# Attention and FFN on eight cores: one order of work for all engines laid out anew, with four equal loop passes

### Which function is being tuned?

```python
def layernorm(x): return (x - mean(x)) / sqrt(var(x) + 1e-5)

# x: 64 x 128 x 512, ctx: 64 x 128 x 256, 32 heads of 16
q = (layernorm(x) @ Wq).reshape(b, n, 32, 16)
k, v = split(ctx @ Wkv, 2)                       # each to 32 heads of 16
q, k = apply_axial_rope(q, pos), apply_axial_rope(k, pos)
logits = einsum('bqhd,bkhd->bhqk', q, k) * 16 ** -0.5
attn = einsum('bhqk,bkhd->bqhd', softmax(logits), v)
x = x + attn.reshape(b, n, 512) @ Wout + bout

# weights of 4 bits with one scale per 128 inputs; I = 1408
gate_up = einsum('bsh,oh->bso', layernorm(x), dequant_fp4(gate_up_packed, gate_up_scales))
h = silu(gate_up[..., :I]) * gate_up[..., I:]
y = einsum('bsi,hi->bsh', h, dequant_fp4(down_packed, down_scales))
x = x + y / sqrt(mean(y * y) + 1e-6)
```

### Which lines change?

The work is the same; the order of the calls is new in the prologue, the loop and the end, on all engines. The loop still has four passes, but its boundary and its content are laid out anew. The high and the low rows of a stack are issued by calls of their own (`spread_q_high`, `spread_q_low`, and the same for k). The products with the values are issued in pairs of units, now also across the loop's boundary, and bias additions of GpSimd stand in each pass ahead of the rotation.

```diff
+            def spread_q_rows(n, copy, part):
+
+                rows = 2 * HD * copy
+                sp.dma_start(b.qstack[n % 2][rows:rows + 2 * HD, :, :].bitcast(F32).rearrange("r m n -> r (m n)"),
+                             b.qT[:, part, :, :].bitcast(F32).rearrange("p g n -> p (g n)")).then_inc(
+                                 sem.q_stacked[n % 2], 16)
+
+            def spread_q_high(n):
 
 
                 sp.wait_ge(sem.qhi_done, n + 1)
 
                 wait(sp, sem.s_done, UNITS * (n - 1))
-                for copy, part in ((0, 0), (2, 0), (1, 1)):
-
-                    if part == 1:
-                        sp.wait_ge(sem.qlo_done, n + 1)
-                    rows = 2 * HD * copy
-                    sp.dma_start(b.qstack[n % 2][rows:rows + 2 * HD, :, :].bitcast(F32).rearrange("r m n -> r (m n)"),
-                                 b.qT[:, part, :, :].bitcast(F32).rearrange("p g n -> p (g n)")).then_inc(
-                                     sem.q_stacked[n % 2], 16)
-
-            def spread_k(n):
+                spread_q_rows(n, 0, 0)
+                spread_q_rows(n, 2, 0)
+
+            def spread_q_low(n):
+
+                sp.wait_ge(sem.qlo_done, n + 1)
+                wait(sp, sem.s_done, UNITS * (n - 1))
+                spread_q_rows(n, 1, 1)
+
+            def spread_k_rows(n, copy, part):
+
+                for half in range(2):
+                    rows = HD * (2 * copy + half)
+                    sp.dma_start(b.kstack[n % 2][rows:rows + HD, half, :, :].bitcast(F32).rearrange("r m n -> r (m n)"),
+                                 b.kT[64 * half:64 * half + 64, part, :, :].bitcast(F32).rearrange(
+                                     "p g n -> p (g n)")).then_inc(sem.k_stacked[n % 2], 16)
+
+            def spread_k_high(n):
 
 
                 sp.wait_ge(sem.khi_done, n + 1)
 
                 wait(sp, sem.kstack_set, min(n + 1, 2))
                 wait(sp, sem.s_done, UNITS * (n - 1))
-                for copy, part in ((0, 0), (1, 0), (2, 1)):
-                    if part == 1:
-                        sp.wait_ge(sem.klo_done, n + 1)
-                    for half in range(2):
-                        rows = HD * (2 * copy + half)
-                        sp.dma_start(b.kstack[n % 2][rows:rows + HD, half, :, :].bitcast(F32).rearrange("r m n -> r (m n)"),
-                                     b.kT[64 * half:64 * half + 64, part, :, :].bitcast(F32).rearrange(
-                                         "p g n -> p (g n)")).then_inc(sem.k_stacked[n % 2], 16)
+                spread_k_rows(n, 0, 0)
+                spread_k_rows(n, 1, 0)
+
+            def spread_k_low(n):
+
+                sp.wait_ge(sem.klo_done, n + 1)
+                wait(sp, sem.kstack_set, min(n + 1, 2))
+                wait(sp, sem.s_done, UNITS * (n - 1))
+                spread_k_rows(n, 2, 1)
 
             def load_piece(i):
...
@@ -199,48 +215,58 @@
 
             load_x(0)
             sp.dma_start(tmp.pos[:, :, :], A_pos).then_inc(sem.pos_loaded, 16)
-            load_ctx(0)
             sp.dma_start(tmp.wkv[:, :, 0:DIM], A_wkv[:, 0:DIM].rearrange("(k p) n -> p k n", p=P)).then_inc(
                 sem.wk_loaded, 16)
+            load_ctx(0)
             sp.dma_start(tmp.wq[:, :, :], A_wq.rearrange("(k p) n -> p k n", p=P)).then_inc(sem.wq_loaded, 16)
-            load_piece(0)
             load_x(1)
-            load_ctx(1)
             sp.dma_start(tmp.wkv[:, :, DIM:2 * DIM], A_wkv[:, DIM:2 * DIM].rearrange("(k p) n -> p k n", p=P)).then_inc(
                 sem.wv_loaded, 16)
+            sp.dma_start(tmp.wo[:, :, :], A_wo.rearrange("(k p) n -> p k n", p=P)).then_inc(sem.wo_loaded, 16)
+            load_piece(0)
+            load_ctx(1)
+            spread_k_high(0)
+            spread_k_low(0)
+            spread_q_high(0)
+            spread_q_low(0)
+            load_ctx(2)
             sp.dma_start(b.gu_scale[:, :, :], A_gus).then_inc(sem.gu_scale_loaded, 16)
-            sp.dma_start(tmp.wo[:, :, :], A_wo.rearrange("(k p) n -> p k n", p=P)).then_inc(sem.wo_loaded, 16)
-            spread_k(0)
-            spread_q(0)
-            load_piece(1)
             load_x(2)
             load_x(3)
-            load_ctx(2)
-            load_ctx(3)
-            load_x(4)
-            spread_k(1)
-            spread_q(1)
-            spread_k(2)
+            load_piece(1)
             load_piece(2)
-            spread_q(2)
+            spread_q_high(1)
+            spread_q_low(1)
+            spread_k_high(1)
+            spread_k_low(1)
             sp.dma_start(c.bout[:, :], A_bout.rearrange("(a n) -> a n", a=1).broadcast_to([P, DIM])).then_inc(
                 sem.bout_loaded, 16)
+            load_x(4)
+            load_ctx(3)
+            spread_q_high(2)
+            spread_q_low(2)
+            spread_k_high(2)
+            spread_k_low(2)
 
             for t in range(1, 5):
-                load_ctx(t + 3)
                 if t + 4 < tiles:
                     load_x(t + 4)
+                load_ctx(t + 3)
                 load_piece(t + 2)
-                spread_q(t + 2)
-                spread_k(t + 2)
-
+                spread_q_high(t + 2)
+                spread_k_high(t + 2)
+                spread_k_low(t + 2)
+                spread_q_low(t + 2)
+
+            load_piece(7)
             sp.wait_ge(sem.q_done, tiles)
             sp.dma_start(tmp.dn_scale[:, :, :], A_dns.rearrange("(a g) o -> a g o", a=1).broadcast_to(
                 [P, KI, DIM])).then_inc(sem.dn_scale_loaded, 16)
-            spread_k(7)
-            spread_q(7)
-            load_piece(7)
+            spread_q_high(7)
+            spread_k_high(7)
+            spread_k_low(7)
             load_piece(8)
...
@@ -309,61 +335,61 @@
             pool.wait_ge(sem.const_set, 5)
             pool.affine_select(out=c.ident16[:, :], in_=c.ident16[:, :], compare_op=ALU.not_equal, fill=1.0, base=0,
                                pattern=[[-1, P]], channel_multiplier=1).then_inc(sem.ident16_set, 1)
+            set_zeros(b.kstack[0])
             set_zeros(b.kstack[1])
+            rstd(0)
+            rope_add_k(0)
             set_values()
-            rstd(0)
-            set_zeros(b.kstack[0])
-            rope_add_k(0)
             rstd(1)
+            rope_add_q(0)
             value_weight_low(0)
-            rope_add_q(0)
             value_weight_low(1)
             out_weight_low(0)
             out_weight_low(1)
             out_weight_low(2)
-            out_weight_low(3)
             rope_add_q(1)
             rope_add_k(1)
+            out_weight_low(3)
             rstd(2)
             rope_add_q(2)
             rope_add_k(2)
             rstd(3)
+            add_bias(0)
+            add_bias(1)
+            add_bias(2)
 
             for t in range(1, 5):
+                add_bias(t + 2)
                 rope_add_q(t + 2)
+                rstd(t + 3)
                 rope_add_k(t + 2)
-                rstd(t + 3)
-                add_bias(t - 1)
-
-            add_bias(4)
-            add_bias(5)
-            add_bias(6)
+
             add_bias(7)
             rope_add_q(7)
             rope_add_k(7)
             norm.rstd(pool, 0)
             down_low(pool, 0)
             down_low(pool, 1)
+            f.add_halves(pool, 0, 0, 1)
+            f.add_halves(pool, 0, 0, 0)
+            f.add_halves(pool, 0, 1, 0)
+            f.h_low(pool, 0, 0)
             down_low(pool, 2)
-            f.add_halves(pool, 0, 0, 0)
-            f.add_halves(pool, 0, 0, 1)
-            f.h_low(pool, 0, 0)
-            f.add_halves(pool, 0, 1, 0)
-            down_low(pool, 3)
             f.add_halves(pool, 0, 1, 1)
             f.add_halves(pool, 0, 2, 0)
             f.h_low(pool, 0, 1)
+            down_low(pool, 3)
             f.add_halves(pool, 0, 2, 1)
             f.h_low(pool, 0, 2)
             f.add_halves(pool, 0, 3, 0)
             f.add_halves(pool, 0, 3, 1)
...
@@ -499,202 +525,202 @@
 
 
 
+            weight_high(K_PARTS[0])
+            weight_high(K_PARTS[1])
+            sine_tables()
             ctx_hi(0)
-            weight_high(K_PARTS[0])
-            sine_tables()
             x_hi(0)
-            weight_high(K_PARTS[1])
             weight_high(Q_PARTS[0], SOFTMAX_SCALE)
             weight_high(Q_PARTS[1], SOFTMAX_SCALE)
             weight_high(Q_PARTS[2], SOFTMAX_SCALE)
             weight_high(Q_PARTS[3], SOFTMAX_SCALE)
             exponential_table()
+            k_hi(0)
             weight_high(V_PARTS[0])
-            k_hi(0)
-            gate_up_scales()
             weight_high(V_PARTS[1])
             weight_high(O_PARTS[0])
+            weight_high(O_PARTS[1])
+            weight_high(O_PARTS[2])
             q_hi(0)
+            weight_high(O_PARTS[3])
             x_hi(1)
             v_copy(0)
-            weight_high(O_PARTS[1])
-            weight_high(O_PARTS[2])
-            weight_high(O_PARTS[3])
             ctx_hi(1)
             exps(0, 0)
+            q_hi(1)
             exps(0, 1)
```

(296 more changed lines are left out.)

185 lines of the change are left out of this document (95 added, 90 removed).

### What did one profiled run look like?

The page is one execution under the profiler, slowest core; times in us unless marked ns, Lnnn a source line. Parts: engine busy times, 40 slices in busy tenths (PEclk is TensorE's granted clock), DMA queues, the critical chain, the costliest instruction groups (busy, mean ns, idle before and its releaser), DMA issues.

```text
span 363.3 us, 6362 instructions; the slowest of 8 cores (358.2 to 363.3 us)
## 1 busy us (share of the span) xinstructions
PE 325.7 (90%) x2172; PEld 262.9 (72%) x2172; DVE 281.4 (77%) x492; ACT 257.6 (71%) x592; POOL 157.7 (43%) x151
## 2 busy tenths in 40 slices
PE   0357798999999999799998999999999999999994
PEld 0235585978878888687876776788888878888873
DVE  5976979799898988989999969765766585655573
ACT  1833498889989898688979987556576666666553
POOL 8354404013130401803020258658656696565743
PEclk9997899899999999899999999999999999999998
DMA  6939575968859294955950000000000020000003
GB/s 141 304 59 122 129 124 87 126 117 111 124 74 120 66 122 55 115 61 173 132 57 1 2 2 1 0 2 0 1 2 0 0 109 9 0 0 3 0 0 115
DMA packets 17455, 24.19 MB, mean 67 GB/s; under 512 B 6416, under 2 KB 7440, under 8 KB 17296
## 3 DMA queue, kind: packets, MB, share of 16 engines
q1 hardware_dynamic: 17424, 23.79, 38.8%
HBM read 9.11 MB, written 2.10 MB: 31 GB/s over the span
## 4 chain that ended last, share of the span: by engine, by line
PE 67%; DVE 22%; DMA 3%; issue 3%; POOL 3%; ACT 1%; SPq 0%; POOLq 0%; DVEq 0%; ACTq 0%
PE et_ps L1796 8%; PE scores L1778 7%; PE scores L1779 7%; PE misc_a L1086 5%; PE et_ps L1097 5%; PE misc_c L1086 5%; PE misc_b L1796 4%; PE misc_a L1778 4%; PE av_ps L1796 4%; DVE shift L831 3%; PE misc_a L1779 3%; PE scores L1161 3%; PE av_ps L1183 3%; DVE value L71 3%; DVE sign L68 3%
## 5 line engine op out<-in xcount | busy, mean ns | idle before, releaser
L449 ACT ACTIVATE e<-scores,shift 128x128 f32<-128x128 f32 x256 | 73.3, 387 | 16.7 <-DVE shift L831 14.3
L1707 DVE SCALAR_TENSOR_TENSOR part<-scores,gu_scale_columns,part 128x512 f32<-128x512 f32 x58 | 43.4, 749 | 27.5 <-ACT part L1646 26.9
L1588 POOL TENSOR_TENSOR part<-part 128x512 f32<-128x512 f32 x43 | 57.6, 1343 | 13.1 <-DVE part L1707 13.1
L1646 ACT ACTIVATE part<-scores,gu_scale_columns 128x512 f32<-128x512 f32 x58 | 39.9, 688 | 31.9 <-PE scores L1779 31.9
L1778 PE MATMUL scores<-zT,w_gu 128*128 128x512 f32 x116 | 46.5, 401 | 0.4 <-DVE part L1707 0.4
L831 DVE TENSOR_REDUCE shift<-scores 128x4 f32<-128x512 f32 x64 | 43.1, 682 | 4.1 <-PE scores L1161 4.0
L1779 PE MATMUL scores<-zT,w_gu 128*128 128x512 f32 x116 | 45.3, 390 | 0.0
L273 POOL TENSOR_TENSOR qr<-qr,sine_products 128x512 f32<-128x512 f32 x8 | 10.5, 1312 | 77.3 <-DVE sine_products L807 77.3
L1595 POOL TENSOR_TENSOR h<-part,h 128x512 fp32r<-128x512 f32 x21 | 28.1, 1337 | 34.0 <-ACT h L1666 34.0
L1097 PE MATMUL et_ps<-ident,e 128*128 128x128 f32 x256 | 40.1, 283 | 1.9 <-ACT e L449 1.8
L458 ACT ACTIVATE et<-et_ps 128x512 f32<-128x512 f32 x64 | 37.8, 623 | 2.7 <-PE av_ps L1183 1.8
(11 more groups left out here) (141 smaller groups left out, 705.0 us busy)
## 6 DMA issues: line engine op xcount, KB each, us to landing
kstack<-kT SPq DMA_DIRECT2D x48, 128.0 KB, 5.8
qstack<-qT SPq DMA_DIRECT2D x24, 256.0 KB, 6.9
x_all<-in_x SPq DMA_DIRECT2D x8, 256.0 KB, 7.9
out<-x_all SPq DMA_DIRECT2D x8, 256.0 KB, 2.1
dn_scale<-in_L_ffn_down_scales SPq DMA_DIRECT2D x1, 1408.0 KB, 7.4
ctx<-in_ctx SPq DMA_DIRECT2D x8, 128.0 KB, 7.8
wkv_raw<-in_L_xattn_Wkv SPq DMA_DIRECT2D x2, 512.0 KB, 9.0
wq_raw<-in_L_xattn_Wq SPq DMA_DIRECT2D x1, 1024.0 KB, 11.3
```

The lines of the kernel that those rows point to most:

```text
L449: last = act.activation(b.e[u % 2][:, i * P:(i + 1) * P], S[u % 2][:, i * P:(i + 1) * P], ACT.Exp, bias=b.shift[u % 2][:, i:i + 1])
L1588: engine.tensor_tensor(x[:, :], x[:, :], b.part[kind][1][i % RING][:, :], ALU.add).then_inc(sem.up_added if kind else sem.gate_added, 1)
L1646: act.activation(part[:, :], bank[:, :], ACT.Copy, scale=scale).then_inc(sem.act_scaled, 1)
L1707: dve.scalar_tensor_tensor(out=part[:, :], in0=bank[:, :], scalar=scale, in1=part[:, :], op0=ALU.mult, op1=ALU.add).then_inc(sem.dve_scale ...
```

### What were the times without the change?

| | |
|---|---|
| three runs | 378.55, 362.77, 378.08 us |
| profiled execution | 365.11 us, span of its slowest core 363.3 us |
| span of the eight cores | 358.2 to 363.3 us |
| busy in the span of the slowest core | TensorE 325.7 us (90%), VectorE 281.4 (77%), ScalarE 257.6 (71%), GpSimd 157.7 (43%) |
| TensorE busy in 0 to 20 and 20 to 40 us | 5.70 and 11.71 us |
| TensorE busy in 80 to 100, 100 to 120, 120 to 140 us | 19.54, 19.50, 19.51 us |
| TensorE busy in 260 to 363.3 us | 97.57 us |

### What was predicted before the run?

The prediction took attention to be TensorE-bound after the first tile, so gains come from the start and two seams: 10 us of 363, a third taken back by new waits, -7 us, giving 356 us, range 349 to 365.

### Did it help?

Run time went down by 2.9%.

The changed kernel takes 353.49 us (median of 4 runs, 352.94 to 354.31). Its ratio to the kernel before is 0.9713 with a 95% interval of 0.9645 to 0.9782. That is 10.4 us of 364, the mean of the 362.77 and 365.21 us of the kernel before. Executions in which some cores were held at a lower clock throughout (near 378 us) are left out of every time and ratio, and of the profile of the four pieces together only a core outside that group is shown.

What follows compares the result with a forecast made beforehand.

Steps and rivals of the forecast that it cites:

- The last seam: Boundary behind the attention loop: bias additions spread and the unpack step earlier remove a 2.19 us wait and slow clock, -3.5 us.
- The passes: Attention loop: only 0.5 us of each 21.2 us pass is a TensorE wait, so at most 2 us gained.
- The start: Start of attention: key projection of tile 1 ahead of the first scores fills the 2.33 us query wait, -2.4 us.
- The first seam: At 61 us: three of four unpack steps earlier, the last behind the first maxima, against 1.77 us idle, -2.5 us.
- less up to 1 us: Start: the order for tile 0 itself (key weights first, ctx transpose behind that of x) could cost up to 1 us.
- New waits that take back a third: Second division behind two maxima, low query stack issued last, reordered end: take back a third of the 10 us.
- the reordered end: End of the attention stage: its new order counted among the new waits, with no size of its own.

### Why was the prediction right in its time and direction, and wrong in three of its steps?

The forecast was 356 us, a range of 349 to 365 and most likely faster by over 2%; the measured time is 353.49 us, 2.9% below the kernel before. The main cause of the gain is a collision that the change removes: VectorE's unpack steps ran beside GpSimd's bias additions in the loop passes and at the last seam (the boundary behind the loop, about 148 us; the first seam is the one ahead of it, about 62 us), took up to five times their usual time, and TensorE waited for them. Between the slowest cores 11.1 us were gained. Of that 5.3 us come from the collisions (3.8 us in the passes and at the last seam, 1.5 us of lower clock behind it on that core), 2.9 us from a denser order behind the loop, and 2.9 us from the start and the first seam, where the pieces were not separated. The same 492 operations of VectorE take 267.7 us instead of 281.4, and TensorE, which was busy for 17.81 of the 20 us from 140 us on, is now busy for all 20.

- **The last seam, forecast -3.5 us: right.** The forecast put the wait of 2.19 us to an unpack step beside the bias additions left to the end of the loop, and 1.8 us to the lower clock behind it. The stretch between the last two unpack transposes there takes 20.5 us instead of 22.9 (2.4 us), and the stretch behind it was 1.6 us longer on the cores that had shown the lower clock. The cause is shown both ways. With only the bias additions put back, the changed kernel took 358.19 us, 4.7 us more, with a wait of 2.03 us and the slow unpack step back. With only the additions and their load moved, the kernel before lost the wait, and the stretch from the second pass to the seam took 61.6 us instead of 65.3; it was only 2.4 us faster as a whole, because the additions now fell on the unpack step of the first seam, and its second pass started 2.1 us later.
- **The passes, forecast at most -2 us: right.** A pass fell from 21.2 to 20.5 us, 1.4 us over the two passes behind the first. The 0.5 us waits were collisions too: with only the bias additions moved, in the kernel before, the passes took 20.5 us as well. VectorE's new list does the same without them, since the passes stayed at 20.5 us with the additions put back.
- **The start, forecast -2.4 us for the key projection of tile 1 put into the wait for the stacked queries: this step failed.** Done alone it changed nothing (ratio 1.0011, interval 0.9986 to 1.0037). The projection had to wait 1.73 us itself, for the low part of the context from VectorE, and put the first scores off by 1.0 us; by 50 us TensorE was where it had been. In the changed kernel, too, the first scores start at 38.10 us, and started at 38.27 before.
- **The first seam, forecast -2.5 us because three unpack steps are done earlier and the last one stands behind the first maxima: this step failed, as that move alone gave 1 us at most.** On the slowest core of the changed kernel the second pass starts 2.9 us earlier; the forecast had 4.9 us for start and seam, less up to 1 us. The move of VectorE's unpack steps alone, in the kernel before, took the median of the cores from 360.5 to 359.5 us in a single execution and left the start of the first pass where it was: the wait of 1.77 us became waits of 0.82 and 0.98 us. The changed kernel also has the low part of the queries ahead of the last unpack step and GpSimd's additions behind it; both showed as waits where they were missing (0.98 us, and 2.98 us with the additions on that step). Which of the moves on TensorE and ScalarE the gain needs besides was not separated. The first pass itself took 21.4 us before and 20.5 after on the slowest cores, but 20.5 to 20.6 us already before on cores 0, 2, 3 and 5, which had a clock of 1.00 from 60 to 80 us: this 0.9 us goes with the clock there, which was 0.91 on the slowest core, and part of it is paid earlier now (0.83 from 40 to 60 us instead of 0.93).
- **New waits that take back a third, 3.4 us, among them the reordered end: this step failed, with the wrong sign.** TensorE has no wait left in the passes, and the end gives 2.9 us (193.8 us from the last seam to the last product of the FFN instead of 196.7 at the same clock). With only the lists behind the loop and their loads taken from the change the kernel before was 3.2 us faster.

That the time came so close is in part luck, as errors on both sides offset each other. The start and the first seam gave 2.0 us less than forecast and the passes 0.6 us less; the last seam gave 0.4 us more, the 3.4 us of new waits did not come, and the end gave 2.9 us that were not forecast. Between the spans of the slowest cores that makes 11.1 us where 7 were forecast; the time is only 2.5 us below the forecast also because that counted from the fastest run before, 362.77 us, while the profiled one took 365.11.

The sum of single moves is not the change: four of them together in the kernel before (VectorE's move at the first seam, the bias additions, their load, the end with its loads) reached 361.18 us in a single execution, with the bias additions falling on the unpack step of the first seam and a new wait of 2.98 us. That the rest is worth about 7 us more (medians of the cores 357.9 and 350.7 us) shows how far the lists depend on each other. What the separate issue of high and low rows and the values in pairs are worth was not measured by itself; TensorE waits for neither stack in the passes.

### What carries over to other kernels?

When a simple operation of VectorE takes several times its usual duration, look at what GpSimd runs at that moment, and count the excess as a wait. A group of small GpSimd operations "left for later" is not free where VectorE feeds TensorE: put it where VectorE works out of PSUM or waits anyway. Move a call together with the DMA that feeds it; twice here a better order was slower (by 2 and 8 us) only because its data was still issued at the old place.

### What did the runs show of the hardware?

VectorE's unpack operations, which read and write SBUF, wait for a whole GpSimd addition: 0.22 us became 1.31 us, 0.40 became 1.35, beside additions that kept their own 1.26 us. The normalisation, also from SBUF to SBUF, took 1.45 us beside an addition instead of 0.54. The operations that read scores or products from PSUM did not wait: the maxima took 0.67 to 0.69 us in both situations. Nor did every operation that reads SBUF: the statistics of x took 0.68 us beside the additions too. The Trainium skill, "SBUF — State Buffer", section "Who interferes with whom", says that VectorE and GpSimd share one of VectorE's two pairs of ports, that this is an exclusive lock, and that the one that comes second is blocked fully and not throttled. The trace agrees: each blocked operation lasts about one addition longer, and the additions are not slowed.

The clock differs from core to core in one execution. At the last seam of the kernel before, TensorE waited 2.2 us on four cores and 1.0 us on the four others; three of the four with the long wait then showed a clock of 0.91 for the stretch from 140 to 160 us and lost 1.6 us, and none with the short wait did; the fourth (core 0) kept 1.00. So the removed wait paid twice on the cores that set the time.
